# Gate and up pieces fetched in another order, empty places skipped, and weight copies begun earlier and widened

**Trace summary.** The page is one execution under the profiler, slowest core; times in us unless marked ns, Lnnn a source line. Parts: engine busy times, 40 slices in busy tenths (PEclk is TensorE's granted clock), DMA queues, the critical chain, the costliest instruction groups (busy, mean ns, idle before and its releaser), DMA issues.

```text
span 1647.4 us, 23554 instructions; the slowest of 8 cores (1627.5 to 1648.5 us)
## 1 busy us (share of the span) xinstructions
PE 1322.4 (80%) x8034; PEld 676.1 (41%) x8189; DVE 437.4 (27%) x807; ACT 557.0 (34%) x639; POOL 530.0 (32%) x544
## 2 busy tenths in 40 slices
PE   2699879999999889979799587785977967466885
PEld 1254225666566545434344243342433423222332
DVE  5363982222221246613311011110110110000111
ACT  5355847888889422221011011110111111111110
POOL 5061971221010322300403244342542543223341
PEclk9899999999999999999999798897997988778898
DMA  9667679998989997696456979888888797989883
GB/s 242 136 156 109 90 103 111 116 113 99 165 116 156 134 223 206 191 185 110 77 90 174 171 141 219 139 212 146 146 211 143 139 227 135 222 146 237 137 204 51
DMA packets 67333, 252.42 MB, mean 153 GB/s; under 512 B 36840, under 2 KB 40952, under 8 KB 49016
## 3 DMA queue, kind: packets, MB, share of 16 engines
q0 software_dynamic: 56832, 208.86, 73.6%
q1 hardware_dynamic: 10392, 42.06, 8.1%
HBM read 1019.96 MB, written 80.26 MB: 668 GB/s over the span
## 4 chain that ended last, share of the span: by engine, by line
PE 47%; DMA 30%; POOL 6%; issue 6%; DVE 4%; ACT 4%; another core or an unknown queue 2%; DVEq 0%; ACTq 0%; POOLq 0%; SPq 0%
DMA sb<-rgu,ixg 23%; PE PS L493 16%; PE PS L527 8%; PE PS L344 6%; PE PS L326 5%; PE PS L236 4%; PE PS L316 3%; ACT A_T L1103 3%; DMA W<-wkvdT 2%; DMA dw<-sdn 2%; PE PS L404 2%; POOL sb L1377 1%; POOL K L1284 1%; POOL K L1285 1%
## 5 line engine op out<-in xcount | busy, mean ns | idle before, releaser
L493 PE MATMUL PS<-sb,hTr 128*128 x1442 | 364.0, 412 | 179.4 <-DMA sb<-rgu,ixg 177.1
L493 PEld LDWEIGHTS PS<-sb,hTr 128*128 128x128 bf16 x1472 | 152.7, 104 | 379.1 <-issue 237.6
L1103 ACT ACTIVATE A_T<-PS,ebias 128x1024 bf16<-128x1024 f32 x256 | 265.4, 1112 | 54.9 <-PE PS L326 52.9
L1377 POOL DMA_INDIRECT sb<-rgu,ixg x176 | 174.5, 991 | 320.7 <-PE PS L493 266.7
L1141 ACT ACTIVATE t<-PS 128x512 f32<-128x512 f32 x62 | 37.0, 597 | 603.2 <-PE PS L493 566.6
L976 DVE TENSOR_TENSOR a_tm<-t,PS 128x512 bf16<-128x512 f32 x62 | 42.6, 687 | 497.6 <-ACT t L1141 491.3
L527 PE MATMUL PS<-dd,aT 128*128 128x512 bf16 x713 | 166.8, 384 | 8.6 <-DMA dd<-dnb,ixd 7.3
L344 PE MATMUL PS<-V,A_T 128*128 128x129 bf16 x2048 | 164.1, 220 | 10.7 <-DVE AO L681 9.5
L344 PEld LDWEIGHTS PS<-V,A_T 128*128 128x128 bf16 x2048 | 137.9, 98 | 75.9 <-issue 20.1
L326 PE MATMUL PS<-q,K 128*128 128x512 bf16 x470 | 142.7, 378 | 11.2 <-issue 5.8
L1275 POOL DMA_DIRECT2D dnb<-rdn x128 | 63.0, 493 | 250.1 <-DMA dnb<-rdn 248.2
(11 more groups left out here) (233 smaller groups left out, 1275.5 us busy)
## 6 DMA issues: line engine op xcount, KB each, us to landing
dnb<-rdn POOLq DMA_DIRECT2D x128, 256.0 KB, 8.9
x_in<-x_perm SPq DMA_DIRECT2D x16, 1024.0 KB, 8.0
x_ot<-x_perm SPq DMA_DIRECT2D x8, 1024.0 KB, 10.3
gu<-sgu POOLq DMA_DIRECT2D x8, 1024.0 KB, 16.7
out<-x_ot SPq DMA_DIRECT2D x8, 1024.0 KB, 9.5
out<-eo POOLq DMA_DIRECT2D x8, 1024.0 KB
WoT<-woT POOLq DMA_DIRECT2D x1, 6144.0 KB, 43.6
sb<-rgu POOLq DMA_DIRECT2D x3, 2048.0 KB
```

Of the source, the lines that this page charges most:

```text
L493: mm = e.matmul(PS0[:, b0 + n * 512:b0 + (n + 1) * 512], tok[:, kk * P:(kk + 1) * P], w, start=(kk == 0), stop=(kk == 15))
L1103: e.activation(t["A_T"][g % 4][:, :], PS0[:, (g % 2) * 1024:(g % 2 + 1) * 1024], AF.Exp, bias=t["ebias"][:, h:h + 1], scale=SCL).then_inc( ...
L1377: e.indirect_dma_start(out=k.sb[:, side - SB0:side - SB0 + 16384].bitcast(BF16), out_offset=None, in_=d["rgu"][:, :], in_offset=bass.Indir ...
```

**Timings so far.**

- time, median of 3 runs: 1660.51 us (1658.7 to 1660.88)
- the profiled execution, its own time: 1650.17 us
- spans of the cores in it: 1627.5 to 1648.5 us
- granted TensorE clock of the cores: 0.921 to 0.926
- TensorE busy (slowest core's page): 1322.4 us, 80%
- VectorE, ScalarE, GpSimd busy: 437.4, 557.0, 530.0 us
- software DMA queue: 208.86 MB, 73.6% of 16 engines' span
- chain of waits by engine: PE 47%, DMA 30%, POOL 6%

**Task.**

```python
x = x + attention(layernorm(x))          # latent q and kv of 512, 16 heads of 128, rotary copies
x = x + ffn(layernorm(x))

def ffn(x):                               # B, S, D = 4, 2048, 2048; E, F, K = 8, 1024, 2
    ht = rmsnorm(x).reshape(-1, D)
    probs = softmax(ht @ router_w)
    topv, topi = top_k(probs, K)
    topv = topv / sum(topv)
    w_dense = zeros((t, E)).at[arange(t)[:, None], topi].set(topv)
    g = einsum('td,edf->tef', ht, w_gate)
    u = einsum('td,edf->tef', ht, w_up)
    eo = einsum('tef,efd->ted', silu(g) * u, w_down)
    moe = einsum('te,ted->td', w_dense, eo)
    sh = silu(ht @ sw_gate) * (ht @ sw_up) @ sw_down
    return moe + sh
```

**Modification.**

- The rule for the block in which piece q is fetched is `0 <= nbr * (3 - q) - 4 * fst < 4` in place of `0 <= nbr * q - 6 * fst < 6`: pieces 3 and 2 come first and piece 0 last, in four steps over an expert's blocks in place of a rule by six.
- Gathers from `hd` (but for the first two) and additions to `out` have a bound of 1023, so that places without a token move nothing.
- The copies to HBM as bf16 are 160 in place of 128: the 32 new ones hold piece 3 of the four odd experts (`gub`), which is gathered from there.
- The copies begin after the sixth normalized tile: 10 then, 4 after the second table, 8 after the loads of W3, W5 and the router, 36 in the rotation loop (24 before), and the rest as before with other counts.

```diff
--- before.py
+++ after.py
@@ -196,7 +196,7 @@
     dram("sgu", [1024, 4096]); dram("sdn", [512, 4096])
     dram("zpad", [P, H]); dram("tab0", [NR * P, 2], U32)
     dram("out", [NTOK + P, H], F32, "ExternalOutput")
-    dram("dnb", [NE * 256, 8192], BF16, "Internal")
+    dram("dnb", [NE * 256, 8192], BF16, "Internal"); dram("gub", [NE * 64, 8192], BF16, "Internal")
     dram("hd", [NTOK + P, H], BF16, "Internal"); dram("tab", [NR * P, 2], U32, "Internal")
     k.d = d
     t = {}
@@ -922,7 +922,7 @@
         rg.up()
         e.tensor_sub(t["fst"][:, :], t["iob"][:, :], t["fst"][:, :]).then_inc(rg.h, 1)
         e.wait_ge(rg.h, rg.up())
-        e.tensor_scalar(t["fst"][:, :], t["fst"][:, :], 6.0, None, ALU.mult).then_inc(rg.h, 1)
+        e.tensor_scalar(t["fst"][:, :], t["fst"][:, :], 4.0, None, ALU.mult).then_inc(rg.h, 1)
         rg.up()
         e.tensor_tensor(d4, over_x("nbr", 4), over_b(t["io4"][:, :], 4), ALU.mult).then_inc(rg.h, 1)
         e.wait_ge(rg.h, rg.up())
@@ -930,7 +930,7 @@
         e.wait_ge(rg.h, rg.up())
         e.tensor_scalar(m4, d4, 0.0, None, ALU.is_ge).then_inc(rg.h, 1)
         e.wait_ge(rg.h, rg.up())
-        e.scalar_tensor_tensor(d4, d4, 6.0, m4, ALU.is_lt, ALU.mult).then_inc(rg.h, 1)
+        e.scalar_tensor_tensor(d4, d4, 4.0, m4, ALU.is_lt, ALU.mult).then_inc(rg.h, 1)
         rg.up()
 
         e.tensor_scalar(t["eg"][:, :], t["eb"][:, :], 128.0, 128.0 + SKIP, ALU.mult, ALU.add).then_inc(rg.h, 1)
@@ -946,6 +946,11 @@
         e.tensor_tensor(m4, d4, over_x("mk", 4), ALU.mult).then_inc(rg.h, 1)
         e.wait_ge(rg.h, rg.up())
         e.scalar_tensor_tensor(ix[:, 0:4, :], m4, -SKIP, x4, ALU.mult, ALU.add).then_inc(rg.h, 1)
+        e.wait_ge(rg.h, rg.up())
+
+        e.scalar_tensor_tensor(x4[:, 3, :], t["eb"][:, :], -64.0, x4[:, 3, :], ALU.mult, ALU.add).then_inc(rg.h, 1)
+        e.wait_ge(rg.h, rg.up())
+        e.tensor_scalar(x4[:, 3, :], x4[:, 3, :], -128.0 - 3.0 * NE * P, None, ALU.add).then_inc(rg.h, 1)
         rg.up()
         e.tensor_scalar(t["mk"][:, :], t["odd"][:, :], -1.0, 1.0, ALU.mult, ALU.add).then_inc(rg.h, 1)
         e.wait_ge(rg.h, rg.up())
@@ -1252,12 +1257,28 @@
             e.tensor_tensor(out[:, :], out[:, :], t["ttmp"][:, :], op).then_inc(s["g_tab"], 1)
             e.wait_ge(s["g_tab"], 2 * c + (1 if op == ALU.subtract else 2))
 
+
+
+    def cast(lo, hi):
+        for r in range(lo, hi):
+            if r >= 4:
+                e.wait_ge(ld[f"pc{r % 4}"], 16 * (r // 4))
+            if r < 128:
+                dst, src, r0 = d["dnb"], d["rdn"], 16 * r
+            else:
+                x, c = divmod(r - 128, 8)
+                dst, src, r0 = d["gub"][16 * (r - 128):, :], d["rgu"][(3 * NE + 2 * x + 1) * P + 16 * c:, :], 0
+            e.dma_start(out=dst[r0:r0 + 16, :], in_=src[r0:r0 + 16, :]).then_inc(ld[f"pc{r % 4}"], 16)
+
     table(0)
+    e.wait_ge(s["s_xln"], 6)
+    cast(0, 10)
     e.wait_ge(s["s_xln"], 9)
     e.dma_start(out=t["W4"][:, :].rearrange("p (k m) -> p k m", m=QHW),
                 in_=d["wkupT"].rearrange("(k p) m -> p k m", p=P)).then_inc(ld["w4"], 16)
     e.dma_start(out=t["selk"][:, :], in_=d["selk"][:, :]).then_inc(ld["selk"], 16)
     table(1)
+    cast(10, 14)
     e.wait_ge(s["s_xln"], 14)
     e.dma_start(out=t["W3"][:, :].rearrange("p (k m) -> p k m", m=QHW),
                 in_=d["wqupT"].rearrange("(k p) m -> p k m", p=P)).then_inc(ld["w3"], 16)
@@ -1266,14 +1287,7 @@
     e.dma_start(out=t["router_sb"][:, :].rearrange("p (k e) -> p k e", e=NE),
                 in_=d["router"].rearrange("(k p) e -> p k e", p=P)).then_inc(ld["router"], 16)
 
-
-
-    def cast(lo, hi):
-        for r in range(lo, hi):
-            if r >= 4:
-                e.wait_ge(ld[f"pc{r % 4}"], 16 * (r // 4))
-            e.dma_start(out=d["dnb"][16 * r:16 * r + 16, :], in_=d["rdn"][16 * r:16 * r + 16, :]).then_inc(ld[f"pc{r % 4}"], 16)
-
+    cast(14, 22)
 
     for u in range(24):
         ct, j = divmod(u, 4)
@@ -1283,19 +1297,19 @@
         e.wait_ge(s["v_rp"], u + 1)
         e.tensor_tensor(out[8 + j][:, c0:c0 + 512], ra[:, 0:512], ra[:, 512:1024], ALU.subtract)
         e.tensor_tensor(out[12 + j][:, c0:c0 + 512], ra[:, 1024:1536], ra[:, 1536:2048], ALU.add).then_inc(s["g_rp"], 1)
-        cast(u, u + 1)
+        cast(22 + (3 * u + 1) // 2, 22 + (3 * u + 4) // 2)
 
     e.dma_start(out=d["hd"][NTOK:NTOK + P, :], in_=d["zpad"][:, :]).then_inc(ld["zh"], 16)
-    cast(24, 92)
+    cast(58, 126)
 
     wo = t["WoT"][:, :].rearrange("p (k m) -> p k m", m=H)
     wod = d["woT"].rearrange("(k p) m -> p k m", p=P)
     e.wait_ge(s["t_pv"], 128)
     e.dma_start(out=wo[:, 0:12, :], in_=wod[:, 0:12, :]).then_inc(ld["wo"], 16)
-    cast(92, 106)
+    cast(126, 138)
     e.wait_ge(s["t_pv"], 192)
     e.dma_start(out=wo[:, 12:16, :], in_=wod[:, 12:16, :]).then_inc(ld["wo"], 16)
-    cast(106, 128)
+    cast(138, 160)
     e.wait_ge(s["t_v"], 64)
     for c in range(4):
         e.dma_start(out=t["gu"][c][:, :], in_=d["sgu"][c * P:(c + 1) * P, :]).then_inc(ld[f"gu{c}"], 16)
@@ -1337,7 +1351,7 @@
     e.iota(t["c30"][:, :], [[-1, 8]], base=30, channel_multiplier=0, allow_small_or_imprecise_dtypes=True)
     e.memset(t["cu"][0][:, 0:4], 0.0)
     e.memset(t["cu"][1][:, 0:4], 0.0)
-    e.iota(t["io4"][:, :], [[1, 4]], base=0, channel_multiplier=0, allow_small_or_imprecise_dtypes=True)
+    e.iota(t["io4"][:, :], [[-1, 4]], base=3, channel_multiplier=0, allow_small_or_imprecise_dtypes=True)
     e.iota(t["io8"][:, :], [[NE * P, 8]], base=0, channel_multiplier=1, allow_small_or_imprecise_dtypes=True)
     e.iota(t["srcA"].bitcast(U32)[:, :].rearrange("p (t x) -> p t x", x=2)[:, :, 0], [[P, 8]], base=0,
            channel_multiplier=1)
@@ -1350,6 +1364,9 @@
         n = min(2 ** x, NR - 2 ** x)
         e.tensor_scalar(t["pw2"][:, 2 ** x:2 ** x + n], t["pw2"][:, 0:n], float(2 ** 2 ** x), None,
                         ALU.mult).then_inc(s["g_id"] if x < 4 else s["g_p2"], 1)
+
+    lim, lim_dn, lim_tok = e.to_reg(NE * 512 - 1), e.to_reg(NE * 256 - 1), e.to_reg(NTOK - 1)
+    lim_odd = e.to_reg(NE * 64 - 1)
 
     def give(i):
 
@@ -1363,20 +1380,20 @@
         else:
             e.indirect_dma_start(out=d["out"][:, :],
                                  out_offset=bass.IndirectOffsetOnAxis(ap=t["tki"][:, i - 8:i - 7], axis=0),
-                                 in_=t["eo"][i % 2][:, :], in_offset=None,
+                                 in_=t["eo"][i % 2][:, :], in_offset=None, bounds_check=lim_tok, oob_is_err=False,
                                  compute_op=ALU.add).then_inc(ld[f"eo{i % 2}"], 16)
 
-    lim, lim_dn = e.to_reg(NE * 512 - 1), e.to_reg(NE * 256 - 1)
 
     def ahead(r):
+
 
 
         for q in range(4):
             e.wait_ge(s["t_wf"], 12 * (r + 8) + 2 * q + 2)
             for side, x, sem in ((SIDE1[q], q, f"ge{q}"), (SIDE0[q], 4 + q, f"go{q}")):
-                e.indirect_dma_start(out=k.sb[:, side - SB0:side - SB0 + 16384].bitcast(BF16), out_offset=None, in_=d["rgu"][:, :],
+                e.indirect_dma_start(out=k.sb[:, side - SB0:side - SB0 + 16384].bitcast(BF16), out_offset=None, in_=d["gub" if x == 7 else "rgu"][:, :],
                                      in_offset=bass.IndirectOffsetOnAxis(ap=t["ixg"][:, x * NR + r:x * NR + r + 1], axis=0),
-                                     bounds_check=lim, oob_is_err=False).then_inc(ld[sem], 16)
+                                     bounds_check=lim_odd if x == 7 else lim, oob_is_err=False).then_inc(ld[sem], 16)
 
     for c in range(2):
         e.wait_ge(ld[f"xs{c}"], 16 * 4)
@@ -1406,11 +1423,16 @@
         n = i + 2
         if 8 <= n < NB:
 
-            if i >= 8:
+
+            rows = bass.IndirectOffsetOnAxis(ap=t["tki"][:, n - 8:n - 7], axis=0)
+            if i < 8:
+                e.indirect_dma_start(out=t["hg"][n % 2][:, :], out_offset=None, in_=d["hd"][:, :],
+                                     in_offset=rows).then_inc(ld[f"hg{n % 2}"], 16)
+            else:
                 e.wait_ge(s["t_hT"], 2 * (i - 8) + 2)
-            e.indirect_dma_start(out=t["hg"][n % 2][:, :], out_offset=None, in_=d["hd"][:, :],
-                                 in_offset=bass.IndirectOffsetOnAxis(ap=t["tki"][:, n - 8:n - 7], axis=0),
-                                 ).then_inc(ld[f"hg{n % 2}"], 16)
+                e.indirect_dma_start(out=t["hg"][n % 2][:, :], out_offset=None, in_=d["hd"][:, :],
+                                     in_offset=rows, bounds_check=lim_tok, oob_is_err=False,
+                                     ).then_inc(ld[f"hg{n % 2}"], 16)
         if 8 <= i + 1 < NB:
 
             b = i + 1 - 8
@@ -1419,7 +1441,7 @@
                 e.wait_ge(s["t_wf"], 12 * 7 + 8)
                 first(3, 4096, 8192)
                 for c in range(4):
-                    e.wait_ge(ld[f"pc{c}"], 16 * 32)
+                    e.wait_ge(ld[f"pc{c}"], 16 * 40)
             if i >= 8:
                 ahead(i - 8)
             for q in range(2):
```

**Effect.** The kernel now needs 5.9% less time.

The changed kernel takes 1562.12 us (median of 4 runs, the fastest 1556.92) beside 1659.61 us: a ratio of 0.9413 with a 95% interval of 0.9354 to 0.9472. The profiled execution took 1556.92 us; its cores span 1523.9 to 1555.4 us at a granted clock of 0.950 to 0.958 (0.921 to 0.926 before).

The account below looks back on a forecast made before the run. The prediction took the DMA engines to bound the kernel in the routed blocks. It summed -85 us of waits and +15 us for copies to -70 us, giving 1590 us, range 1550 to 1637.

Parts of the forecast that it names:

- The stage is bound by the DMA queue and the bursts on it: Routed blocks, 904 to 1636 us: DMA engines bind; TensorE waits 171.1 us for pieces, and order matters as much as load.
- The queue's work falls from 613 to 535 us, under TensorE's 561: Routed blocks: fewer bytes cut software queue time from 613 to about 535 us; without piece waits the stage needs about 561.
- the four pieces read as bf16: Routed blocks: four pieces read 2 MB in place of 4 MB each, saving 25 us of queue time.
- Why the order matters: Routed blocks: three-block experts fetch pieces 2, 1, 1 and not 2, 2, 0, leaving one burst of two per expert.
- 11 MB of empty places: Routed blocks: 896 empty places no longer fetch 4 KB or add 8 KB; 11 MB, about 53 us of queue time.
- 85 us of waits gone: Routed blocks: about 85 of TensorE's 171 us of waits for gate and up pieces were expected to go.
- Some of it is lost again as the fuller TensorE's clock sinks: Routed blocks: a fuller TensorE's granted clock, 0.83 and 0.84 in two windows, sinks a little, losing some of the 85 us.
- 12 us for the rotation loop, one and a half copies a step in place of one: Rotation stage, paced by GpSimd: steps go from 2.98 to about 3.5 us, adding 12 us over 24 steps.
- "A few us" for the copies ahead of it: Ahead of the rotation stage: 22 copies may delay weight loads by a few us.
- The rival at 1675 us: Piece wait is gather latency, saving only 15 us; early copies delay W3, W4, W5 loads and rotation 30 us; slower: 0.08.

**Why the forecast of 1590 us had the right side and was 28 us too slow.**

The main cause, outright: TensorE waited in the routed blocks for gate and up weights, 177 us of a stage of 730 us, and two small parts of the change took 77 us of this wait away. Fetching the pieces in the order 3, 2, 1, 0, spread more evenly over an expert's blocks, gave 4.0% alone; leaving out places without a token gave 2.6% alone; both together, with the copies as before, ran at 0.9382 of the time before (0.9341 to 0.9422), as fast as the whole change at 0.9413 (0.9354 to 0.9472). The rest of the change, copies begun earlier and 32 more of them, cost about 20 us ahead of the routed blocks and gave back about as much in them.

Point by point:

- **The stage is bound by the DMA queue and the bursts on it: right.** The forecast said that load and order matter about alike. Order alone cut the median stage from 730 to 670 us, empty places alone to 688, both to 632. With the order alone DMA was busy 96% of the stage on one core: the queue was then full, and only fewer bytes could help. With the empty places alone it was busy 80%, while TensorE still waited 142 us: there the bursts were the limit.
- **The queue's work falls from 613 to 535 us, under TensorE's 561: wrong, though the bytes were right.** On one core it fell from 619 to 556 us. The empty places took off 54 us when they alone were left out, as forecast (53), and the four pieces read as bf16 28 to 36 us on three cores (25 forecast). But asked for in the new order the same bytes held the queue longer, 652 us in place of 619, for which the forecast had no term. TensorE's own 561 us were too high too: the kernel before, with no piece of experts 1 to 7 fetched, was busy for 499 us, since the forecast's figure held the slow matmuls behind the waits. After the change TensorE is busy 528 us and the DMA engines 92% of 611 us, so the queue is still the longer of the two. So the sum in which the queue falls below TensorE did not come true, and that the 85 us named beside it came within 11 us of the waits is in part luck.
- **Why the order matters.** Before it reads a piece, each block waits for what the block before issued for that piece, though the next expert alone needs it. Under the old rule a three-block expert asked for two pieces in each of two blocks, 25 us of queue time at 12.4 us a piece (with no piece of experts 1 to 7 fetched, the DMA engines were busy 347 us less for 28 pieces), in a block of 22 us (that stage took 500 us for 23 blocks), and for none in the third. The new rule asks for 2, 1, 1, so only one block of such an expert is overbooked. The forecast counted three-block experts only. With 23 blocks for 8 experts at least one has two blocks or fewer: by the two rules an expert of two blocks goes from 3, 1 pieces to 2, 2, and one of four blocks from 2, 1, 1, 0 to 1, 1, 1, 1, so these get more even as well. How many of each kind a core had is not recorded. The timeline of a core after the change shows long waits in a block at 1150 us, behind blocks with waits of 1.65 us at most (pieces of 16 matmuls, with the idle time before them in brackets); that this is the block behind two fetches is inferred:

```profile
1129.60 3.61 PE L493 MATMUL PS<-sb,hTr 128*128 x16 [1.65 <-DMA sb<-gub,ixg]
...
1136.31 4.48 PE L527 MATMUL PS<-dd,aT 128*128 128x512 bf16 x20
1150.77 5.97 PE L493 MATMUL PS<-sb,hTr 128*128 x16 [9.98 <-DMA sb<-rgu,ixg]
1163.77 9.75 PE L493 MATMUL PS<-sb,hTr 128*128 x32 [7.02 <-DMA sb<-rgu,ixg]
```

- **11 MB of empty places: right.** The whole kernel moved 241.42 MB with that part alone, 252.42 before.
- **85 us of waits gone: about right.** The median core's wait went from 177 to 81 us, 96 us.
- **"Some of it is lost again as the fuller TensorE's clock sinks": wrong, and the term that was mis-sized.** The granted clock in the stage rose from 0.87 to 0.94, and TensorE's busy time fell from 546 to 528 us for the same matmuls. The reason can be read in the lines above. After 1.65 us of idling 16 matmuls take 3.61 us; after 9.98 us they take 5.97 us. The granted clock of the same stretches, in the last column but two, was 1.00 there and 0.50 here, the lower of its two levels, before it rose again:

```profile
1129.60:1133.20 3.60, 3.60 (x17) 1.72 (x18) 0.00 (x0) 0.00 (x0) 0.96 (x1) 1.00 1.03 232
1150.77:1154.00 3.23, 3.23 (x8) 1.24 (x9) 0.00 (x0) 0.00 (x0) 0.00 (x0) 0.50 1.03 178
1154.00:1156.70 2.70, 2.70 (x9) 0.90 (x7) 0.00 (x0) 0.00 (x0) 0.00 (x0) 0.71 0.94 164
```

The Trainium skill, "TensorE: Matmul & The Clock Gate", section "What's actually happening", says that the throttled clock of 1.2 GHz is the default and that activity releases it; these windows agree, with 0.50 behind the idle stretch and 1.00 behind steady work. The kernel before, with no piece of experts 1 to 7 fetched, ran the whole stage at a clock of 1.00, in 499 us of busy time, if on weights that were not the right ones. So a long wait was paid twice, once as idle time and once as slow matmuls behind it: 177 and 47 us before. The waits gave 96 us, the clock 18 and not a loss, and a few us are other waits, which makes -119 us for the stage where -85 was forecast: 11 us of the difference are waits, 18 the clock.
- **12 us for the rotation loop, one and a half copies a step in place of one: right.** On core 3 steps of 2.98 us became steps of 3.6 us on average (from 173.1 to 256.1 us in 23 steps), 14.5 us for all.
- **"A few us" for the copies ahead of it: too small.** The forecast allowed 3 us for the 22 copies issued before the rotation loop. The rotation's first matmul came 8 us later (154.9 to 162.9 us on core 3): the copies share the DMA engines with the tile loads, whose median landing went from 8.0 to 10.1 us. VectorE waited 9.2 us for tile loads between 60 and 150 us and for none before, and the tiles that ScalarE normalized at 128.75 and 133.22 us came at 135.15 and 140.21. GpSimd then began the rotation another 3 us late, as its last early copy was not issued until 172.6 us. With the loop that makes 25 us, and 29 at the first routed block of this core, where 15 were forecast. The median of the cores is 21. With the copies begun in the rotation loop, one a step, the loop ended at 236 us on core 3 (233 before, 259 with the whole change), so the early copies and the faster pace are the cause of nearly all of the 25 us.
- **The rival at 1675 us had two halves.** That early copies hold up the front by 30 us was nearly so (25 in the rotation's end, 29 at the first routed block). That the wait is the latency of each fetch, so that only 15 us would be saved, did not hold: leaving out the empty places alone took 36 us off the waits, the order alone 53.
- **What the copies were worth, which the forecast did not ask as such.** Without the 32 new copies but with the early start the stage took 633.3 us, with them 611.2: 22 us (19 by the mean of the cores) for halving the reads of four pieces, where 25 us of queue time were forecast. The early start cost 16 to 19 us, and the new copies need it: with all 160 copies begun at the rotation stage the kernel ran at 0.9676 of the time before. GpSimd issues the copies and the bias additions of the output projection in one order, the copies were not done when attention was, and TensorE of the slowest core stood still for 61.8 us. The Trainium skill, "DMA: Bandwidth & Descriptors", section "SWDGE vs HWDGE vs iDMA", says that a DMA which casts is issued from GpSimd only; no run here tried another engine, and all f32 to bf16 copies of this kernel are GpSimd's.

The sum on one core: +29 ahead of the routed blocks, -118 in them, -3 behind, -92 us in all, against -70 forecast.

Left open: how the 21 us of start divide between the copies beside the first tiles and the pace in the rotation loop was read from the trace and not run. The share of the gather from `hd` and of the addition to `out` in what the empty places gave was not run either. That blocks wait for fetches which only the next expert needs was not tested by a kernel that counts them apart.

**What to carry to other kernels.**

When a stage waits for prefetched weights, look at the DMA share beside the wait: with the DMA engines busy 85% of the stage here, the same bytes asked for more evenly gained 4.0% and 9% fewer bytes gained 2.6%, and with the share at 96% it was fewer bytes that gained again. Do not count on the queue's time per byte to stay: it rose with the new order. Count TensorE's long waits at more than their length, since the matmuls behind it run at the lower clock: 177 us of waits cost about 230 us here. And price work moved to "free" time where it lands: the copies under attention had to begin earlier to be done in time, and that start cost about what they gave.

**What the runs showed of the hardware that was not expected.**

- With no wait for pieces TensorE had a granted clock of 1.00 from 890 to 1385 us on all 8 cores, at a busy share of 98.6 to 100%. With 177 us of waits in 730 us it was granted 0.87, with 81 us in 611 us 0.94. Denser work did not lower it. That kernel multiplied by weights that were not fetched; on the right operands attention, 95% busy from 260 to 400 us, had 1.00 as well.
- An indirect DMA whose rows are all out of bounds still costs GpSimd 0.99 us to issue, as one with its rows in bounds does, and hardly anything that TensorE saw: with every piece fetch of that kind its waits for pieces were 0.5 us (median of the cores).
- The same 127.5 MB, asked for more evenly, held the DMA engines longer: 652 us in place of 619 on core 3, 649 in place of 629 on core 0, 656 in place of 625 on core 5.
